# Order of the last but one macro step in three edge layers of a graph network: sums and weighings ahead of, the segment-maximum chain behind, the wait for the last gathered rows

## The chip, the cores and the metric

The kernel runs on one core of one Trainium2 chip. The metric is the device time of one execution in microseconds (us). Three runs of the kernel before gave 6529.5, 6526.99 and 6525.01 us, median 6526.99.

## What is computed

The input is a graph with 6250 nodes of 256 features and 200000 edges, sorted by their destination. Three graph attention layers follow each other (two of a first block, one of a second), each with 8 heads of 32 channels. The reference of a layer, cut to what matters:

```python
xp = (x @ W).reshape(-1, 8, 32)
alpha = a_src[src] + a_dst[dst] + a_edge          # no a_edge in the third layer
alpha = leaky_relu(alpha, 0.2)
m = segment_max(alpha, dst)
ex = exp(alpha - m[dst])
out = segment_sum(xp[src] * ex[:, :, None], dst) / segment_sum(ex, dst)
```

After the second layer come a residual and a layer norm; after the third a residual product, a layer norm, a feed-forward net of width 1024 with gelu and a last layer norm.

## The kernel before

**Tiling.** Nodes lie in 49 windows of 128. Edges are cut in blocks of 128; two blocks that end in the same window are a step, eight steps a macro step M. A layer has 830 steps, thus 104 macro steps, M = 0 to 103, of which the last (M = 103) has only six steps, twelve blocks. The function `edges` is run three times, for layer l = 0, 1, 2, with a barrier of all engines in between.

**Engines.** Each engine has a program of its own, written out by hand, and they meet at semaphores only. In an engine's program the order is the order of the text, so a wait holds up all that stands behind it.

- GpSimd (POOL) gathers the source rows of each block from DRAM by an indirect DMA (line 885) into one of three buffers `gbuf`. The rows of M wait for the sums of M - 3.
- ScalarE (ACT) makes the one-hot matrices (lines 900 to 919) and, in `exponentials(M+1)` (lines 925 to 929), the exponentials that the macro step M+1 starts from. In its `body(M)` of layer 1, `node_normal` (lines 946 and 948) for a finished window stands ahead of `exponentials(M+1)`; it waits for `node_scale` of VectorE. In layer 2 four `gelus` (line 1029) and `front_turned` (line 1019) stand ahead of `exponentials(M+1)`.
- TensorE (PE) multiplies one-hot matrix and weighted rows, one `sums(M, s)` per step (line 1126: two products of 128x128 by 128x264, each recorded as two instructions), and does the transposes and small products of the chain: `turn_logits` (1132), `move_ends` (1136), `move_carries` (1140, 1141), `turn_maxima` (1145). In layer 2 the feed-forward products (`ups`, line 1198; `downs`, lines 1208 and 1214) are spread over the same body in four calls `products(0)` to `products(3)`.
- VectorE (DVE) weighs the gathered rows with the exponentials, four blocks at a time, in `quarter(0)` to `quarter(3)` (line 1311), adds each step's sum to the accumulator (`add`, line 1322) and does the elementwise part of the chain for the macro step M+1.

**The chain for M+1.** In the body of M, VectorE runs `add_sources(M+1)` (line 1336, it waits for all gathered rows of M+1; then 1341), `tile_maxima` (1348 to 1350), `carries` (1359 to 1367), `maxima` (1373 to 1377) and `differences` (1386, 1387, and 1390 in layer 2). Between each two of them TensorE turns or moves the result. ScalarE's `exponentials(M+1)` wait for `differences`, and the macro step M+1 starts from these.

**The order in the body.** `to(e)` issues the sums (on TensorE) or adds (on VectorE) up to step e of the eight. VectorE's order before is: quarters 0 and 1, `rescale`, work for a finished window (`node_begin`, or in layer 2 `node_scale`, `last_scale`, `front_maxima`), `add_sources` with `to(1)` inside, quarter 2, `to(2)`, `tile_maxima`, `to(3)`, quarter 3, `to(4)`, `carries`, in layer 1 `node_scale`, `to(5)`, `maxima`, `to(6)`, `to(7)`, `differences`, in layer 1 `node_sum`, `to(8)`. TensorE's order before is: `to(2)`, `turn_logits`, `products(0)`, `to(4)`, `move_ends`, `front_turn`, `products(1)`, `to(6)`, `move_carries`, in layer 0 `node_turn`, `products(2)`, `to(7)`, `turn_maxima`, `products(3)`, `to(8)`, in layer 1 `node_turn`, then the logits of M+2. So the chain of M+1 and the sums of M are interleaved.

At M = 102 the window finished last but one (number 47) is begun, the feed-forward half `ups(22, 4)` to `ups(22, 7)` is due in layer 2, and `front_turn(46)`. Window 48, the last, is complete after M = 103.

Of the kernel before, what the change touches and what calls it, by code (L numbers as in the profile page):

```python
# [26 lines left out]
S = G // J  # L27
# [6 lines left out]
MACROS = T // G  # L34
# [614 lines left out]
def edges(nc, sem, A, m, d, psum, l, out=None):  # L649
# [38 lines left out]
    with ExitStack() as ctx:  # L688
# [88 lines left out]
        with nc.Block() as block:  # L777
# [318 lines left out]
            def _(pe):  # L1096
# [122 lines left out]
                def body(M):  # L1219
                    begun = RANK_AFTER.get(M - 1)  # L1220
                    going = RANK_AFTER.get(M - 2)
                    turning = RANK_AFTER.get(M - 3) if l == 2 else None
                    k_up, up_half = UP_AT.get(M, (None, 0)) if l == 2 else (None, 0)
                    i_down = DOWN_AT.get(M) if l == 2 else None
                    live, more, ahead = M < MACROS, M + 1 < MACROS, M + 2 < MACROS
                    at, w = 0, []

                    def to(eighth):
                        nonlocal at
                        for s in range(at, min(eighth * S // 8, steps_of(M)) if live else 0):  # L1230
                            sums(M, s)
                        at = eighth * S // 8

                    def products(q):
                        if k_up is not None:
                            ups(k_up, 4 * up_half + q)
                        if i_down is not None:
                            downs(i_down, q)
                    if live:
                        pe.wait_ge(onehot_ready, M + 1)  # L1240
                        pe.wait_ge(den_ready, M + 1)
                    to(2)
                    if ahead:
                        w += windows_of(ENG.PE, M + 2, 0)
                    if more:
                        turn_logits(M + 1)
                    if going is not None and l < 2:
                        node_project(going)
                    products(0)
                    to(4)  # L1250
                    if ahead:
                        w += windows_of(ENG.PE, M + 2, 1)
                    if more:
                        move_ends(M + 1)
                    if turning is not None:
                        front_turn(turning)
                    products(1)
                    to(6)
                    if ahead:
                        w += windows_of(ENG.PE, M + 2, 2)  # L1260
                    if more:
                        move_carries(M + 1)
                    if begun is not None and l == 0:
                        node_turn(begun)
                    products(2)
                    to(7)
                    if ahead:
                        w += windows_of(ENG.PE, M + 2, 3)
                    if more:
                        turn_maxima(M + 1)  # L1270
                    if going is not None and l == 1:
                        node_residual(going)
                    products(3)
                    to(8)
                    if begun is not None and l == 1:
                        node_turn(begun)
                    if M == 0 and l == 2:
                        fold_bias()
                    if ahead:
                        if turning is not None:  # L1280
                            pe.wait_ge(o_t_ready, turning + 1)
                        logits(M + 2, w)
# [14 lines left out]
            def _(dve):  # L1297
# [221 lines left out]
                def body(M, ns, w):  # L1519
                    live, more = M < MACROS, M + 1 < MACROS  # L1520
                    begun = RANK_AFTER.get(M - 1)
                    going = RANK_AFTER.get(M - 2)
                    turning = RANK_AFTER.get(M - 3) if l == 2 else None
                    i_sum = SUM_AT.get(M) if l == 2 else None
                    k_out = OUT_AT.get(M) if l == 2 else None
                    w_next = []
                    at = 0

                    def to(eighth):
                        nonlocal at  # L1530
                        for s in range(at, min(eighth * S // 8, steps_of(M)) if live else 0):
                            add(M, s, w)
                        at = eighth * S // 8

                    def quarter(q):
                        nonlocal w_next
                        if live:
                            weigh(M, q)
                        if more:
                            w_next += windows_of(ENG.DVE, M + 1, q)  # L1540
                    quarter(0)
                    quarter(1)
                    if live:
                        rescale(M, w)
                    if turning is not None:
                        node_scale(turning)
                    if k_out is not None:
                        last_scale(k_out)
                    if i_sum is not None:
                        last_sums(i_sum)  # L1550
                    if begun is not None:
                        ns[begun] = node_window(ENG.DVE, begun)
                        if l < 2:
                            node_begin(begun, ns[begun])
                        else:
                            front_maxima(begun, ns[begun])
                    if more:
                        add_sources(M + 1, lambda: to(1))
                    quarter(2)
                    to(2)  # L1560
                    if more:
                        tile_maxima(M + 1)
                    to(3)
                    quarter(3)
                    to(4)
                    if more:
                        carries(M + 1)
                    if begun is not None and l == 1:
                        node_scale(begun)
                    if going is not None and l == 2:  # L1570
                        front_rows(going, ns[going])
                    to(5)
                    if more:
                        maxima(M + 1)
                    to(6)
                    if going is not None and l < 2:
                        node_logits(going, ns[going])
                    to(7)
                    if more:
                        differences(M + 1)  # L1580
                    if begun is not None and l == 1:
                        node_sum(begun)
                    to(8)
                    if M == 0 and l == 2:
                        fold()
                    return w_next
# [51 lines left out]
```

## Time and profile before

| | before |
|---|---|
| median of three runs | 6526.99 us |
| profiled execution | 6524.61 us |
| its span | 6522.9 us |
| granted TensorE clock, mean | 0.843 |
| PE busy | 5056.1 us (78%) |
| DVE busy | 4365.1 us (67%) |
| ACT busy | 4205.7 us (64%) |
| POOL busy | 4763.3 us (73%) |

The profiled execution took 6524.61 us, of which 6522.9 are the span from the first to the last instruction. Times in the rows are microseconds from the start of the span. Layer 0 ends at some 2217 us, layer 1 at some 4352 us, layer 2 with the span.
### The profile page before, as it was taken

The page shows a single profiled execution, that of the slowest core. Times are in us where ns is not written, and L with a number is a line of the kernel's source. Part 1 is how long each engine was busy: PE and PEld are TensorE (multiplying, and loading weights), DVE is VectorE, ACT ScalarE, POOL GpSimd, SP SyncE. Part 2 cuts the span into 40 slices and gives each one's busy share as a digit, 9 for nine tenths or more (in the row PEclk, how much of TensorE's full clock was granted, in tenths as well). Part 3 has the DMA queues.
Part 4 walks back from the last instruction along what each step waited for, and adds up shares of the span by engine and source line. Part 5 has one row for each costly group of instructions (what it writes and reads, how often), then busy time and mean ns, then how long its engine had stood idle before and what let it go on. Part 6 is the DMA issues. An engine that isn't in the chain of part 4 may idle for free. (4 is left out here: it accounts for less than half of the span.)

```text
span 6522.9 us, 133922 instructions
## 1 busy us (share of the span) xinstructions
PE 5056.1 (78%) x31567; PEld 3773.0 (58%) x31567; DVE 4365.1 (67%) x11863; ACT 4205.7 (64%) x8284; POOL 4763.3 (73%) x5032
## 2 busy tenths in 40 slices
PE   6777777777777578887888787867888888888887
PEld 5555555555555455555555555545666666666666
DVE  4666666666666567666666667656777777777675
ACT  4655555555555566666666666655777777777776
POOL 4777777777777577777777777757777777777773
PEclk7888888888888788888888888877998989899899
DMA  7655555555555455555555555544555555555553
GB/s 198 167 148 148 148 151 149 148 148 147 149 151 149 118 149 161 159 158 159 155 155 158 161 159 155 157 129 139 149 151 151 154 150 151 149 152 149 149 151 89
DMA packets 511991, 981.10 MB, mean 150 GB/s; under 512 B 131078, under 2 KB 311087, under 8 KB 511258
## 3 DMA queue, kind: packets, MB, share of 16 engines
q0 software_dynamic: 240240, 675.80, 37.5%
q1 hardware_dynamic: 271018, 296.73, 14.7%
q8 instruction: 313, 5.13, 0.3%
q14 instruction: 420, 3.44, 0.2%
HBM read 924.87 MB, written 47.15 MB: 149 GB/s over the span
## 5 line engine op out<-in xcount | busy, mean ns | idle before, releaser
L885 POOL DMA_INDIRECT gbuf_e<-htab,src_t x4980 | 4734.1, 951 | 1615.4 <-issue 1454.5
L1126 PE MATMUL psum<-gbuf_e,onehot_e 128*128 128x264 f32 (+1 forms) x9960 | 3094.4, 458 | 25.7 <-DVE gbuf_e L1311 23.8
L1126 PEld LDWEIGHTS psum<-gbuf_e,onehot_e 128*128 128x128 f32 x9960 | 2156.8, 226 | 479.7 <-issue 29.6
L1311 DVE TENSOR_TENSOR gbuf_e<-gbuf_e,psum 128x1024 f32<-128x1024 f32 x1248 | 1495.4, 1216 | 206.1 <-ACT psum L925 188.4
L900 ACT ACTIVATE onehot_e<-iota,nd_t 128x128 f32<-128x128 f32 x4992 | 1500.4, 388 | 54.6 <-PE psum L1126 54.1
L1322 DVE TENSOR_TENSOR acc<-acc,psum 128x264 f32 (+1 forms) x2490 | 1062.1, 427 | 596.8 <-PE psum L1126 531.6
L1132 PE MATMUL psum<-ident,alpha_e 128*128 128x128 f32 x312 | 129.3, 414 | 980.1 <-DVE alpha_e L1341 979.9
L1113 PE MATMUL psum<-a_dst,onehot_t_e 128*128 x14976 | 786.6, 170 | 118.1 <-ACT onehot_t_e L919 56.4
L1113 PEld LDWEIGHTS psum<-a_dst,onehot_t_e 128*128 128x128 bf16 x14976 | 697.5, 99 | 244.1 <-issue 140.3
L925 ACT ACTIVATE psum<-dif_e 128x128 f32<-128x128 f32 x312 | 87.1, 279 | 1148.0 <-DVE dif_e L1386 1095.4
L915 ACT ACTIVATE onehot_t_e<-dl_e,pidx 128x2048 bf16<-128x2048 bf16 x312 | 621.4, 1992 | 244.7 <-DMA dl_e<-nd_dram 244.7
L1132 PEld LDWEIGHTS psum<-ident,alpha_e 128*128 128x128 f32 x312 | 52.8, 169 | 1128.5 <-DVE alpha_e L1341 1125.8
L1336 DVE TENSOR_TENSOR alpha_e<-psum,gbuf_e 128x128 f32<-128x128 f32 x312 | 116.3, 373 | 734.9 <-DMA gbuf_e<-htab,src_t 734.0
L906 ACT ACTIVATE onehot_e<-onehot_e 128x2048 f32<-128x2048 f32 x312 | 595.9, 1910 | 9.9
L919 ACT ACTIVATE onehot_t_e<-onehot_t_e 128x2048 bf16<-128x2048 bf16 x312 | 595.6, 1909 | 8.5
L973 ACT ACTIVATE row_e<-psum 128x264 f32<-128x264 f32 x98 | 38.3, 390 | 392.8 <-PE psum L1161 392.7
L1145 PE MATMUL psum<-ident,mx_e 128*128 128x128 f32 x312 | 100.9, 324 | 175.8 <-DVE mx_e L1377 175.0
L1198 PE MATMUL psum<-o_t_e,w_e 128*128 128x256 f32 (+1 forms) x800 | 220.3, 402 | 3.6 <-ACT g_e L1029 3.5
L1214 PE MATMUL psum<-w_e,g_e 128*128 128x256 f32 x784 | 218.9, 406 | 0.0
L1145 PEld LDWEIGHTS psum<-ident,mx_e 128*128 128x128 f32 x312 | 43.9, 141 | 288.0 <-DVE mx_e L1377 284.6
L1109 PE MATMUL psum<-webd,ea_e 128*128 128x64 f32 x832 | 164.3, 281 | 48.2 <-ACT onehot_t_e L919 19.1
L1161 PE MATMUL psum<-wx,h_t_e 128*128 128x272 f32 x392 | 185.6, 622 | 0.7 <-ACT h_t_e L957 0.7
(255 smaller groups left out, 4801.5 us busy)
## 6 DMA issues: line engine op xcount, KB each, us to landing
dl_e<-nd_dram SPq DMA_DIRECT2D x312, 512.0 KB
gbuf_e<-htab,src_t POOLq DMA_INDIRECT x4980
ea_e<-in_ea_b SPq DMA_DIRECT2D x1664, 16.0 KB
link_e<-link_dram SPq DMA_DIRECT2D x312, 64.5 KB
htab<-row_e SPq DMA_DIRECT2D x98, 132.0 KB
link_dram<-link SPq DMA_DIRECT2D x13, 516.0 KB, 7.3
htab<-acc SPq DMA_DIRECT2D x25, 264.0 KB
own_row_e<-htab SPq DMA_DIRECT2D x49, 132.0 KB
```

The source lines that it names most:

```text
L885: pool.indirect_dma_start(out=gbuf[:, M % SLOTS, t, 0:ROW], out_offset=None, in_=d["htab"][l], in_offset=bass.IndirectOffsetOnAxis(ap=m["s ...
L900: last = X.activation(onehot[:, M % 2, t, :], m["iota"][:, :], ACT.Abs, bias=m["nd_t"][:, at:at + 1])
L906: X.activation(onehot[:, M % 2, :, :], onehot[:, M % 2, :, :], ACT.Relu, bias=1.0, scale=-1.0).then_inc(onehot_ready, 1)
L915: n = ch.inc(X.activation(onehot_t[:, b, :, :], dl[:, :, :], ACT.Abs, bias=m["pidx"][:, 0:1]))
L919: X.activation(onehot_t[:, b, :, :], onehot_t[:, b, :, :], ACT.Relu, bias=1.0, scale=-1.0).then_inc(onehot_t_ready, 1)
L1113: last = X.matmul(psA[:, t * H:(t + 1) * H], onehot_t[:, b, t, :], a3[:, bass.ds(w[t // J], 1), q, :].rearrange("p o h -> p (o h)"), start ...
L1126: last = X.matmul(psM[:, step % banks, 0:W], onehot[:, M % 2, t + j, :], gbuf[:, M % SLOTS, t + j, :], start=j == 0, stop=j == J - 1)
L1161: last = X.matmul(psN[:, 0:ROW + H], h_t[:, k, :], m["wx"][l + 1][:, k, :], start=k == 0 and l == 0, stop=k == KT - 1)
L1198: last = X.matmul(psum[:, pair_bank[c % 2], 0:n], w1[:, kk, c * P:(c + 1) * P], o_t[:, k % 2, kk, 0:n], start=kk == 0, stop=kk == KT - 1)
L1214: last = X.matmul(psum[:, pair_bank[b], 0:F], g[:, c, b * P:(b + 1) * P], w2[:, c, :], start=False, stop=c == FT - 1)
L1311: V.tensor_tensor(rows, rows, exP[:, t, :].unsqueeze(3).to_broadcast([P, 4, H, C]), ALU.mult).then_inc(weighted, 1)
L1322: V.tensor_tensor(acc_of(w[s]), acc_of(w[s]), psM[:, step % banks, 0:W], ALU.add).then_inc(added, 1)
```

## The change

In the body of M = 102 (`final`) both programs take another order. TensorE: `to(4)`, `products(0)`, `to(6)`, `products(1)`, `turn_logits`, `to(7)`, `move_ends`, `to(8)`, `move_carries`, `turn_maxima`, and the other parts of the body (`node_turn`, `front_turn`, `products(2)`, `products(3)`) behind. VectorE: after the work for a finished window quarter 2, `to(2)`, quarter 3, `to(5)`, `add_sources` with `to(6)` inside, `tile_maxima`, `to(7)`, `carries`, `to(8)`, `maxima`, `differences`, and behind these `node_scale` and `node_sum` of layer 1 and `front_rows` of layer 2. ScalarE, POOL and the DMA queues of SyncE keep their programs. In the last macro step (M = 103) a `to(8)` is added behind `to(6)` on VectorE.

```diff
 # TensorE, body(M)
-                        at = eighth * S // 8
+                        at = max(at, eighth * S // 8)
...
+                    final = M + 2 == MACROS
+                    if final:
+                        to(4)
+                        products(0)
+                        to(6)
+                        products(1)
+                        turn_logits(M + 1)
+                        to(7)
+                        move_ends(M + 1)
+                        to(8)
+                        move_carries(M + 1)
+                        turn_maxima(M + 1)
+                    more = more and not final
                     to(2)
...
-                    products(0)
+                    if not final:
+                        products(0)
...
-                    products(1)
+                    if not final:
+                        products(1)
 # VectorE, body(M)
-                        at = eighth * S // 8
+                        at = max(at, eighth * S // 8)
...
+                    final = M + 2 == MACROS
+                    if final:
+                        quarter(2)
+                        to(2)
+                        quarter(3)
+                        to(5)
+                        add_sources(M + 1, lambda: to(6))
+                        tile_maxima(M + 1)
+                        to(7)
+                        carries(M + 1)
+                        to(8)
+                        maxima(M + 1)
+                        differences(M + 1)
+                    more = more and not final
                     if more:
                         add_sources(M + 1, lambda: to(1))
-                    quarter(2)
+                    if not final:
+                        quarter(2)
...
-                    quarter(3)
+                    if not final:
+                        quarter(3)
...
                     to(6)
+                    if M + 1 == MACROS:
+                        to(8)
```

## Rows read from the trace of the kernel before

**Rows 1.** Timeline, POOL: a last gather of M = 102, last gathers of three layers

```profile
2167.32 0.95 POOL L885 DMA_INDIRECT gbuf_e<-htab,src_t  x1 [0.30 <-issue]
...
2182.32 0.95 POOL L885 DMA_INDIRECT gbuf_e<-htab,src_t  x1 [0.30 <-issue]
...
4301.83 0.94 POOL L885 DMA_INDIRECT gbuf_e<-htab,src_t  x1 [0.30 <-issue]
...
6439.52 0.95 POOL L885 DMA_INDIRECT gbuf_e<-htab,src_t  x1 [0.30 <-issue]
```

**Rows 2.** Timeline, DVE, layer 0: M = 101, 102, 103; start, duration, instruction, [idle before <-releaser]

```profile
2170.19 0.38 DVE L1336 TENSOR_TENSOR alpha_e<-psum,gbuf_e 128x128 f32<-128x128 f32 x1 [6.49 <-DMA gbuf_e<-htab,src_t]
...
2187.95 0.37 DVE L1336 TENSOR_TENSOR alpha_e<-psum,gbuf_e 128x128 f32<-128x128 f32 x1
...
2197.93 0.28 DVE L1386 TENSOR_TENSOR dif_e<-alpha_e,psum 128x128 f32<-128x128 f32 x1
...
2198.48 0.43 DVE L1322 TENSOR_TENSOR acc<-acc,psum 128x264 f32 x1 [0.20 <-PE psum L1126]
2198.83 2.34 DVE L1311 TENSOR_TENSOR gbuf_e<-gbuf_e,psum 128x1024 f32<-128x1024 f32 x2
...
2202.69 0.42 DVE L1322 TENSOR_TENSOR acc<-acc,psum 128x264 f32 x1
2203.32 0.43 DVE L1322 TENSOR_TENSOR acc<-acc,psum 128x264 f32 x1 [0.21 <-DVE acc L1322]
```

**Rows 3.** Timeline, DVE, layer 1, body of M = 102

```profile
4312.56 0.38 DVE L1336 TENSOR_TENSOR alpha_e<-psum,gbuf_e 128x128 f32<-128x128 f32 x1
...
4319.09 0.23 DVE L1420 TENSOR_SCALAR nmr_e<-rstd_e,mv_e 128x2 f32<-128x2 f32 x1
...
4323.38 0.28 DVE L1386 TENSOR_TENSOR dif_e<-alpha_e,psum 128x128 f32<-128x128 f32 x1
...
4324.32 2.35 DVE L1311 TENSOR_TENSOR gbuf_e<-gbuf_e,psum 128x1024 f32<-128x1024 f32 x2
```

**Rows 4.** Timeline, DVE, layer 2, body of M = 102

```profile
6453.51 0.36 DVE L1336 TENSOR_TENSOR alpha_e<-psum,gbuf_e 128x128 f32<-128x128 f32 x1
...
6466.45 2.35 DVE L1311 TENSOR_TENSOR gbuf_e<-gbuf_e,psum 128x1024 f32<-128x1024 f32 x2 [0.74 <-ACT psum L925]
```

**Rows 5.** Timeline, DVE, layer 2, chain of M = 0 with nothing beside it

```profile
4377.17 0.36 DVE L1336 TENSOR_TENSOR alpha_e<-psum,gbuf_e 128x128 f32<-128x128 f32 x1 [23.52 <-DMA gbuf_e<-htab,src_t]
...
4383.87 0.29 DVE L1386 TENSOR_TENSOR dif_e<-alpha_e,psum 128x128 f32<-128x128 f32 x1 [0.57 <-PE psum L1145]
```

**Rows 6.** Timeline, ACT, layer 1, body of M = 102

```profile
4319.36 0.60 ACT L946 ACTIVATE x_e<-y_e,nmr_e,rstd_e 128x256 f32<-128x256 f32 x1 [4.79 <-DVE nmr_e L1420]
...
4320.47 1.28 ACT L925 ACT_TABLE_LOAD   x1
```

**Rows 7.** Timeline, ACT, layer 2, body of M = 102

```profile
6464.24 0.47 ACT L1029 ACTIVATE g_e<-psum,fb1n_e 128x256 f32<-128x256 f32 x1
6464.74 1.28 ACT L1001 ACT_TABLE_LOAD   x1
...
6466.15 0.26 ACT L925 ACTIVATE psum<-dif_e 128x128 f32<-128x128 f32 x1
```

**Rows 8.** Timeline, PE, layer 2, body of M = 102: one `ups` call

```profile
6463.18 1.03 PE L1198 MATMUL psum<-o_t_e,w_e 128*128 128x256 f32 x4
```

**Rows 9.** Busy time of stretches: length, PE, PEld, DVE, ACT, POOL, granted clock, DMA

```profile
2165.03:2171.16 6.13, 0.00 (x0) 0.00 (x0) 0.97 (x4) 3.10 (x6) 4.61 (x6) 0.81 0.40 110
2171.16:2175.60 4.44, 4.44 (x11) 3.46 (x12) 2.49 (x6) 2.11 (x2) 3.53 (x4) 0.50 0.49 135
...
2186.00:2192.60 6.60, 5.47 (x14) 3.47 (x12) 5.48 (x14) 4.53 (x10) 0.00 (x0) 0.50 0.00 0
...
6449.60:6452.60 3.00, 3.00 (x11) 2.27 (x9) 2.19 (x9) 2.98 (x11) 0.00 (x0) 0.51 0.00 0
6465.10:6467.90 2.80, 0.02 (x1) 0.01 (x1) 1.89 (x3) 2.76 (x6) 0.00 (x0) 1.00 0.14 49
```

**Rows 10.** Busy time of stretches: layer 0, line 1336 of M = 102 to its end

```profile
2187.95:2198.83 10.88, 9.13 (x34) 6.29 (x34) 9.11 (x28) 3.16 (x8) 0.00 (x0) 0.78 0.00 0
```

## The prediction

> **What bounds the kernel now.** I began with the timeline of POOL. In mid-layer it issues gathers back to back, one each 1.25 us (0.95 us and 0.30 us between, [rows 1]), sixteen to a macro step, 20 us; VectorE then stands idle at line 1336 until the rows have landed, 6.49 us at 2170.19 [rows 2]. So for almost a whole layer the gathers set the pace. The change touches one body per layer only, M = 102, so the question is whether the wait for the gathers is still there in that body. The last gather of the rows that line 1336 awaits at 2170.19 was issued at 2167.32: 2.87 us from issue to use [rows 1, 2]. The last gather of layer 0 was issued at 2182.32; with the same 2.87 us its rows are there at 2185.2. Line 1336 of M = 103's chain runs at 2187.95, with no idle time before it [rows 2]. In layer 1 the rows are there at 4301.83 + 2.87 = 4304.7 and line 1336 runs at 4312.56 [rows 1, 3]; in layer 2 at 6442.4, against 6453.51 [rows 1, 4]. M = 103 has only twelve gathers, and the window work ahead of line 1336 takes VectorE's time, so the rows are 2.8, 7.9 and 11.1 us early. **There is no wait for the last gathered rows that sums could fill.** What bounds this body is VectorE's own queue and the chain: of the 10.88 us from line 1336 to the end of the body in layer 0, VectorE is busy 9.11 [rows 10]. The most that any reordering could win is the other 1.77 us.
>
> **The change, part by part.** I count from T0, the start of line 1336 before: 2187.95, 4312.56, 6453.51 [rows 2 to 4]. All ahead of it is unchanged.
>
> Moved ahead of line 1336: two weighings and five adds. The second of a pair of weighings starts 2.34 - 1.22 = 1.12 us after the first; an add behind an add starts 0.63 later (it waits for the one before, 2203.32 - 2202.69); other work behind an add starts 0.35 later (2198.83 - 2198.48) [rows 2]. So weighing 1.12, adds 0.63 + 0.35, weighing 1.12, adds 0.63 + 0.63 + 0.35: 4.8 us. TensorE keeps up: steps 0 to 3 need only quarters 0 and 1.
>
> The chain, now nearly bare: in layer 2's M = 0 it stands alone, 6.70 us from line 1336 to line 1386 (4383.87 - 4377.17, [rows 5]). That is at the low clock with TensorE stopped and started four times; at the full clock I take up to 0.8 off (estimate). The three adds within it fit in its waits for all but about 0.3 us. So 6.2 to 7.0; I take 6.5. Line 1386 then comes at T0 + 11.3 (11.0 to 11.8).
>
> *Layer 0.* Before, line 1386 came at T0 + 9.98, and the first weighing of M = 103 0.90 later, with an add between [rows 2]. After, only the exponential is between, 0.30 for it [rows 7, 4] after the 0.28 of line 1386 and a hand-over, 0.6 in all. 11.3 + 0.6 against 10.88: **+1.0** (0.7 to 1.5).
>
> *Layer 1.* Line 1386 before: T0 + 10.82, the weighing at T0 + 11.76 [rows 3]. Here the move of `node_scale` behind `differences` counts, because ScalarE's program keeps `node_normal` ahead of the exponentials. Before, ScalarE had it and the table load done by 4321.75, while the chain went on [rows 6]; it was hidden at no cost. After, it follows: line 1386 with the three small instructions up to 1420, 0.7 (0.28 and 0.23 are the outer two [rows 3]); both normalizations up to the start of the table load 1.11 (4320.47 - 4319.36); the load 1.28 [rows 6]; exponential and hand-over 0.35. That is 3.45 behind line 1386, where it was 0.94. 11.3 + 3.45 against 11.76: **+3.0** (2.7 to 3.5).
>
> The load is taken at the 1.28 us of its row [rows 6]. In layer 2 the one at 6464.74 starts 0.03 us after the gelu has ended, and the next work follows its end [rows 7]. The Trainium skill, ScalarE: Activation LUTs, section What ACT_TABLE_LOAD costs, gives about as much for the load and a drain of ~1380 ns beside it; the trace shows the load and no such drain. By that figure the sum would be 1.4 us higher.
>
> *Layer 2.* `products(0)` and `products(1)` now lie ahead of `turn_logits`. One `ups` call is 1.03 us [rows 8]; the second holds the turn up by some 0.5. Line 1386 comes at T0 + 11.8. Behind `turn_maxima` come `front_turn` and `ups` 6 (about 1.1 past line 1386), then on ScalarE, which keeps its order, gelu, `front_turned` (0.8 together), and the fourth gelu, table load, factor up to the exponentials, 1.91 (6466.15 - 6464.24, [rows 7]), and 0.30 to the weighing. T0 + 15.9 against 12.94 (6466.45 - 6453.51, [rows 4]): **+3.0** (2.5 to 3.6).
>
> *TensorE's clock.* The full clock held across 2.80 us without work (6465.10, [rows 9]) and was lost in 6.13 us (2165.03, [rows 9]). After, TensorE has, between the last sum of M = 102 and the first of M = 103, only transposes and small products: 4.8 us in layer 0, about 7.5 in layer 1, and 3.7 idle in layer 2 after 2 us of `ups`. I expect the clock to fall in layers 0 and 1, and in layer 2 at even odds. What a fall costs is read from stretches at 0.50: work of 3.00, 4.44 and 5.47 us was done there [rows 9], which at the full clock is half. So 1.5, 2.2 or 2.7 us, and TensorE's sums are in line in M = 103. With 2.1 for each: 4.2 + 1.05 = **+5.2** (0 to 8.1). The Trainium skill, TensorE: Matmul & The Clock Gate, section Why this matters for your kernels, warns of gaps in TensorE's work between bursts; the rows agree, and the change makes such a gap.
>
> *At nothing.* The added `to(8)` at M = 103: that step has six steps, all issued by `to(6)`. The `max` in `at`: only keeps the counter. Register loads of the quarters keep their number. `front_rows` and `node_sum` run while VectorE awaits the exponentials. POOL has finished; SyncE's stores shift with their producers. `node_turn` has its result needed only after two sums of M = 103. What gives cover here is the wait for the exponentials; gone, `node_sum` would add 0.4.
>
> Each delay passes on whole: layer 0 and 1 end in a barrier behind the last window's serial work, and layer 2's tail is one queue on TensorE and ScalarE. **Sum:** 1.0 + 3.0 + 3.0 + 5.2 = 12.2, say 12.5 with a few unseen hand-overs. The profiled execution, 6524.6, becomes 6537; it lies 2.4 under the median of the runs shown, so the forecast against that median is 6527.0 + 12.5 = **6539.5 us**. A measurement of this kernel tells 0.2%, 13 us, from no change; the forecast lies just inside.
>
> **Rivals.**
> - *Slower by more than 0.2%.* Clock loss over 6 us in all: the clock falls in all three layers and each fall costs 2.1 to 2.7, or it falls within the chain, which then takes 7.0. 7.0 + 6.3 = 13.3 up to 8.6 + 8.1 = 16.7: 6540 to 6544. For it: gaps of 4.8 and 7.5 us. Against: 2.80 us was held, and one stretch at the low clock was 3 us only. It decides from 13.05 - 7.0 = 6 us of clock loss.
> - *The clock holds* in at least two layers: 7 to 9.5, 6534 to 6536.5, still no change. For it: the chain's small products keep TensorE from being idle.
> - *The drain is real*: after `node_normal` ScalarE waits as long again as its 1.28 us load [rows 6]. In layer 2 the load was exposed before too. 12.5 + 1.3 = 13.8, 6541. Against: 0.03 us before the load at 6464.74. The Trainium skill, ScalarE: Activation LUTs, section What ACT_TABLE_LOAD costs, has such a drain.
> - *Faster, as the order intends*: the rows are late and the wait of some 6.5 us [rows 2] is filled in each layer, -19.5, 6507. Against: no idle time in front of line 1336 in any of the three bodies. It would decide if rows landed over 5 us later than the 2.87 us that I read.
> - *It does nothing*: not possible as a whole, since the order changes on both engines; only the added `to(8)` is empty.
>
> **The numbers.** Forecast 0.40; slower by clock 0.40; clock holds 0.13; drain 0.03; faster 0.04. So faster 0.04, within 0.2% 0.53, slower 0.43. The range: lowest 7 us of chain without clock loss less some us for the spread of runs, 6531.5; highest 16.7 and the same spread, 6546.
>
> **What would show it.** In the changed profile: line 1336 of M = 103 some 4.8 us later than T0 in each layer, without idle time ahead of it from a DMA; 6.2 to 7.0 us from there to line 1386; in layer 1, lines 1419, 946, 948 and a table load between lines 1386 and 925; in layer 2, the table load for `front_factors` starting near 6467.6; granted clock 0.50 for 3 to 5 us at the start of M = 103 in layers 0 and 1. The prediction is wrong if line 1336 shows a wait for gathered rows, if the weighing of M = 103 comes earlier than before in any layer, or if the ends of the layers shift by less than the weighings do.

## The result and the profile after

The changed kernel took 6543.33 us, median of 9 runs (6538.56 to 6552.43), the kernel before on the same chip 6525.01 us, median of 9 (6521.23 to 6529.95). The ratio is 1.0025 with a 95% interval of 1.0017 to 1.0033: slower by 18.3 us in the medians, where 12.5 had been forecast. The time lies within the range, 6531.5 to 6546, but past the 0.2% within which the forecast stood: of the cases it is the first rival, slower through the clock.

| | before | after |
|---|---|---|
| profiled execution, span | 6522.9 us | 6541.7 us |
| granted TensorE clock, mean | 0.843 | 0.840 |
| PE busy | 5056.1 us | 5086.0 us |
| DVE busy | 4365.1 us | 4363.5 us |
| ACT busy | 4205.7 us | 4206.4 us |
| POOL busy | 4763.3 us | 4761.9 us |

Three engines do the same work in the same time; TensorE's busy time is 30 us longer at the same count of instructions. TensorE's costliest line on the two pages, before and after (busy time and mean of one, then the idle time before and its releaser), has nearly all of that:

```profile
L1126 PE MATMUL psum<-gbuf_e,onehot_e 128*128 128x264 f32 (+1 forms) x9960 | 3094.4, 458 | 25.7 <-DVE gbuf_e L1311 23.8
...
L1126 PE MATMUL psum<-gbuf_e,onehot_e 128*128 128x264 f32 (+1 forms) x9960 | 3124.0, 461 | 29.1 <-DVE gbuf_e L1326 25.5
```

Only a third of it comes from the changed stretches: from the first weighing of M = 102 to the last add of M = 103, over the three layers, TensorE is busy 67.9 us before and 78.3 after. The rest lies outside them, where executions of one kernel differ as well: a second profile of the kernel before has 5071.9 us, two more of the changed kernel 5069.1 and 5069.4.

Line numbers of VectorE grow by 15 in the changed kernel: 1311 is 1326, 1322 is 1337, 1336 is 1351, 1386 is 1401. The timeline of VectorE in layer 0, answering to [rows 2] (start, duration, instruction, idle before):

```profile
2184.30 1.21 DVE L1326 TENSOR_TENSOR gbuf_e<-gbuf_e,psum 128x1024 f32<-128x1024 f32 x1
...
2189.18 0.37 DVE L1351 TENSOR_TENSOR alpha_e<-psum,gbuf_e 128x128 f32<-128x128 f32 x1
...
2193.77 0.43 DVE L1337 TENSOR_TENSOR acc<-acc,psum 128x264 f32 x1 [0.92 <-PE psum L1126]
...
2196.62 0.29 DVE L1401 TENSOR_TENSOR dif_e<-alpha_e,psum 128x128 f32<-128x128 f32 x1 [0.57 <-PE psum L1145]
...
2197.26 2.35 DVE L1326 TENSOR_TENSOR gbuf_e<-gbuf_e,psum 128x1024 f32<-128x1024 f32 x2 [0.27 <-ACT psum L925]
```

T0, the end of the window work, is 2184.30 here. Line 1351 stands 4.88 later (4.8 was worked out), and as before with no idle time ahead of it: there was no wait to fill. From there to line 1401 took 7.44 us, and the add at 2193.77 stood 0.92 for a sum that TensorE made at the low clock (0.50 from 2192.00 to 2199.00, in the table of stretches below).

In layer 1, answering to [rows 3] and [rows 6], VectorE:

```profile
4318.06 0.37 DVE L1351 TENSOR_TENSOR alpha_e<-psum,gbuf_e 128x128 f32<-128x128 f32 x1
...
4324.68 0.29 DVE L1401 TENSOR_TENSOR dif_e<-alpha_e,psum 128x128 f32<-128x128 f32 x1 [0.42 <-PE psum L1145]
...
4325.15 0.23 DVE L1435 TENSOR_SCALAR nmr_e<-rstd_e,mv_e 128x2 f32<-128x2 f32 x1
...
4328.13 2.35 DVE L1326 TENSOR_TENSOR gbuf_e<-gbuf_e,psum 128x1024 f32<-128x1024 f32 x2 [1.66 <-ACT psum L925]
```

and ScalarE:

```profile
4325.41 0.60 ACT L946 ACTIVATE x_e<-y_e,nmr_e,rstd_e 128x256 f32<-128x256 f32 x1 [10.24 <-DVE nmr_e L1435]
4325.92 0.58 ACT L948 ACTIVATE h_in_e<-y_e,nmr_e,rstd_e 128x256 f32<-128x256 f32 x1
4326.52 1.28 ACT L925 ACT_TABLE_LOAD   x1
4327.81 0.28 ACT L925 ACTIVATE psum<-dif_e 128x128 f32<-128x128 f32 x1
```

The first weighing of M = 103 comes 4328.13 - 4324.68 = 3.45 us behind line 1401, the figure of the prediction to the hundredth: ScalarE waited 10.24 us for `node_scale`, then did both normalizations and the table load with the exponentials' input long ready. The load starts 0.02 us behind line 948's end and the exponential follows the load at once; there is no second pause beside it.

In layer 2, answering to [rows 7], ScalarE:

```profile
6478.23 0.47 ACT L1029 ACTIVATE g_e<-psum,fb1n_e 128x256 f32<-128x256 f32 x1 [0.96 <-PE psum L1198]
6478.72 1.28 ACT L1001 ACT_TABLE_LOAD   x1
...
6480.14 0.26 ACT L925 ACTIVATE psum<-dif_e 128x128 f32<-128x128 f32 x1
```

VectorE's line 1401 is at 6475.10, so the exponentials start 5.0 us behind it; the last gelu waited 0.96 for an `ups` that ran at the low clock (0.55 on average from line 1401 to the weighing). The busy time of stretches of the changed kernel (length, PE, PEld, DVE, ACT, POOL, granted clock, DMA), first a part of layer 0's chain with the exponentials, then from the first weighing of M = 103 to its last add in layers 0, 1, 2:

```profile
2192.00:2199.00 7.00, 3.73 (x12) 2.38 (x11) 4.65 (x14) 1.12 (x5) 0.00 (x0) 0.50 0.00 0
...
2197.26:2207.16 9.90, 8.20 (x28) 6.45 (x28) 7.01 (x11) 1.19 (x5) 0.00 (x0) 0.75 0.04 14
4328.13:4341.61 13.48, 11.86 (x30) 8.21 (x30) 7.01 (x10) 0.95 (x4) 0.00 (x0) 0.60 0.03 11
6480.43:6494.23 13.80, 12.32 (x50) 10.34 (x51) 10.04 (x22) 1.80 (x4) 0.00 (x0) 0.80 0.06 14
```

The same stretches of the kernel before, layers 1 and 0:

```profile
4324.32:4333.36 9.04, 7.34 (x30) 5.45 (x30) 7.01 (x11) 0.64 (x4) 0.00 (x0) 1.00 0.09 30
2198.83:2207.01 8.18, 6.50 (x28) 5.24 (x28) 7.00 (x11) 0.92 (x5) 0.00 (x0) 1.00 0.05 17
```

In layer 1 thirty TensorE instructions took 7.34 us at clock 1.00 and 11.86 at 0.60, VectorE's work 7.01 both times. The stretch grew by 4.4 us.

**How the profiles are compared.** The long stretches ahead of M = 102 differ between any two executions: in layer 0 T0 lay at 2187.95 and 2187.11 in two profiles of the kernel before, at 2184.30, 2186.35 and 2188.11 in three of the changed one. So I count each layer from its first weighing of M = 102, which the change leaves alone (2183.44, 4306.19 and 6447.90 in the first profile of before). Three sections follow: to the first weighing of M = 103, on to its last add, on to the end of the layer (of the span in layer 2). All are in us and are differences of rows of the timeline.

| profile | to the weighing, layers 0, 1, 2 | on to the last add | on to the end | sum |
|---|---|---|---|---|
| before | 15.4, 18.1, 18.6 | 8.2, 9.0, 11.8 | 11.2, 20.0, 44.6 | 156.9 |
| before2 | 14.5, 17.0, 18.6 | 9.7, 10.7, 11.8 | 10.2, 20.0, 47.5 | 160.0 |
| after | 17.5, 21.3, 22.9 | 9.9, 13.5, 13.8 | 11.2, 20.0, 47.5 | 177.6 |
| again | 17.6, 22.2, 22.9 | 9.8, 10.5, 13.8 | 10.3, 20.0, 47.4 | 174.4 |
| changed2 | 16.3, 21.0, 21.4 | 11.0, 10.7, 14.6 | 11.2, 20.0, 45.7 | 171.9 |

Means: before 158.5, changed 174.6, **16.2 us more**. To the weighing it is 2.2, 3.9 and 3.9 more (10.0), on to the last add 1.3, 1.7 and 2.2 (5.2), and 0.9 behind that, which is no more than the same section of one kernel varies (44.6 and 47.5 in layer 2 before). The first pair of profiles, 18.8 apart, has 20.7 in these sections and -1.9 ahead of them. The kernel before is not free of the low clock either: from the first weighing of M = 103 to its last add the granted clock was 1.00 in every layer of the first profile, but 0.82 and 0.84 in layers 0 and 1 of `before2`. In the three profiles of the changed kernel it was under 1.00 in every layer, 0.60 to 0.80.

### The profile page after: what moved, and what is told of

Read it like the earlier page. It is cut to its first block and busy times, and to the rows that moved or that the text cites. A ratio compares the mean times of both kernels' runs of the same rounds, so it can differ in the third digit from the quotient of the medians.

```text
span 6541.7 us, 133922 instructions
## 1 busy us (share of the span) xinstructions
PE 5086.0 (78%) x31567; PEld 3790.0 (58%) x31567; DVE 4363.5 (67%) x11863; ACT 4206.4 (64%) x8284; POOL 4761.9 (73%) x5032
## 5 line engine op out<-in xcount | busy, mean ns | idle before, releaser
L1126 PE MATMUL psum<-gbuf_e,onehot_e 128*128 128x264 f32 (+1 forms) x9960 | 3124.0, 461 | 29.1 <-DVE gbuf_e L1326 25.5
L1109 PE MATMUL psum<-webd,ea_e 128*128 128x64 f32 x832 | 163.3, 280 | 46.8 <-issue 18.5
```

What stands on the lines that cost most here:

```text
L1126: last = X.matmul(psM[:, step % banks, 0:W], onehot[:, M % 2, t + j, :], gbuf[:, M % SLOTS, t + j, :], start=j == 0, stop=j == J - 1)
```

## The experiments

**The two kernels once more.** `again` and `changed2` are the changed kernel, `before2` the kernel before, with no edit.

> The changed kernel once more, for a second profile. Intervals are counted from T0, the end of the window work ahead of the chain in M = 102, to the first weighing of M = 103 and to the last add of M = 103. Theory (exposed chain, parts behind it, lost clock): the intervals to the weighing come back within 1 us of 13.0, 15.0 and 17.3 in layers 0, 1, 2; the ones to the last add vary by up to 2.5 us each, since where the clock falls varies. Rival (the loss is spread over the layers by chance): the three intervals do not repeat, or layers differ in length by as much ahead of T0 as behind it and with a sign that makes up the 18 us.

> The kernel before, for a second profile. T0 to the first weighing of M = 103 comes back within 0.5 us of 10.9, 11.8 and 12.9 in layers 0, 1, 2, and T0 to the end of the layer, summed over the layers, within 4 us of 140.4. The stretches ahead of T0 may differ by some 20 us from the first profile. The rival, that the change's cost is chance, needs this sum to come near the 158 to 161 of the changed kernel.

> The changed kernel with more rounds, beside the kernel before on the same chip. Theory: the stretches behind T0 cost 17 to 21 us, so the ratio is 1.0025 to 1.0032. Rival (the layers' long stretches ahead of T0 moved too, by chance or by the build): the ratio is under 1.0015 while the stretches behind T0 are as long as before.

`changed2` against the kernel before on its chip: 6542.78 to 6523.91 us, ratio 1.0031 (1.0019 to 1.0043), as its theory had it. `again` and `before2` are one execution each, 6538.45 and 6532.49 us. The chip of `again` is slower and scatters more (the kernel before has 6543.74 us there, median of 25, 6530.96 to 6551.51), so this one execution says nothing on the ratio.

The table holds the sections. `again` took 13.1, 15.8 and 17.3 us from T0 to the weighing, within 1 us of the first profile as expected; `changed2` took 11.7, 14.6 and 15.8, up to 1.5 less. What varies is where the clock falls, inside the chain or behind it. Layer 0 from line 1351 to line 1401, in the first profile and in `changed2`:

```profile
2189.18:2196.62 7.44, 4.77 (x18) 3.23 (x18) 4.85 (x18) 0.00 (x0) 0.00 (x0) 0.69 0.00 0
...
2192.98:2199.21 6.23, 3.52 (x18) 2.35 (x18) 4.86 (x19) 0.00 (x0) 0.00 (x0) 1.00 0.00 0
```

The instructions are the same; at clock 1.00 they took 6.23 us (6.23 in layer 1 of `changed2` too), with the fall inside 7.44, and 7.61 in layer 0 of `again`. In the first profile the clock fell at some 2192.0, though TensorE's longest idle time in the chain up to there was 1.64 us.

The kernel before varies as well: `before2` reached the weighing 0.9 and 1.1 us sooner than `before` in layers 0 and 1, more than the 0.5 expected, and its sum from T0 on, 143.5, is within the 4 us of 140.4 expected. No profile of before comes near one of the changed kernel in its sum. The loss is not chance. The sections of `changed2`, though, are 13.4 us above the mean of before, where 17 to 21 were expected and its runs show 18.9: some us of the loss have no place in the sections.

**One part alone: the weighings.** `weigh_only` is the kernel before with quarters 2 and 3 ahead of `add_sources` at M = 102 on VectorE; sums, adds and TensorE's program stay.

```diff
+                    final = M + 2 == MACROS
+                    if final:
+                        quarter(2)
+                        quarter(3)
                     if more:
                         add_sources(M + 1, lambda: to(1))
-                    quarter(2)
+                    if not final:
+                        quarter(2)
...
-                    quarter(3)
+                    if not final:
+                        quarter(3)
```

> The kernel before with one part of the change: quarters 2 and 3 ahead of add_sources at M = 102, sums and adds in their old places, TensorE's program untouched. Theory: the chain starts 2.3 us later, but its waits are still filled by the adds; the weighing of M = 103 comes 0.3 to 1.5 us later than before in layers 0 and 1, and the clock holds in M = 103, so T0 to the last add grows by less than 2 us in each. Rival (any later start of the chain costs its whole delay): 2.3 us later in each layer.

Ratio 1.0012 (1.0003 to 1.0022). The sections to the weighing are 18.2, 19.3 and 22.2: against the means of before 3.3, 1.7 and 3.6 more, though the chain began only 2.3 later. In layers 0 and 2 that is above theory and rival, in layer 1 between them, and in layer 0 the clock did not hold in M = 103 (0.83). TensorE's timeline in layer 0 shows why:

```profile
2191.17 0.48 PE L1132 MATMUL psum<-ident,alpha_e 128*128 128x128 f32 x1 [3.58 <-DVE alpha_e L1341]
2191.44 3.73 PE L1126 MATMUL psum<-gbuf_e,onehot_e 128*128 128x264 f32 x8
```

`turn_logits` stands ahead of the sums of steps 2 and 3 in TensorE's order. It waited 3.58 us for the later chain, the sums behind it ran at the low clock (0.50 from 2191.17 to 2195.17), and VectorE's adds waited for them. In layers 1 and 2 the same wait was 4.62 and 3.50 us. A part of the loss is thus the late start of the chain itself: the sum of the sections is 166.1, 7.6 us above the mean of before, about half of the whole.

**The opposite move.** `chain_first` is the kernel before with `add_sources` of M = 103 ahead of the window work on VectorE.

```diff
+                    final = M + 2 == MACROS
+                    if final:
+                        add_sources(M + 1, lambda: to(1))
                     if turning is not None:
                         node_scale(turning)
...
-                    if more:
+                    if more and not final:
                         add_sources(M + 1, lambda: to(1))
```

> The kernel before with the opposite move: at M = 102 VectorE issues add_sources of M = 103 ahead of the window work, since the rows are early. Theory: the window work then lies in the chain's waits and only VectorE's idle time in that body, 1.8 us a layer at most, can be won: from the first weighing of M = 102 to the first of M = 103 falls by 0.5 to 1.5 us a layer, the time by 0 to 5 us. Rival (VectorE's queue is the bound, not the chain): no change within 0.5 us a layer.

Ratio 0.9998 (0.9989 to 1.0007): no change. The chain began 2.1, 5.0 and 4.2 us ahead of the end of the window work, so the rows were there; the sections to the weighing are 14.1, 17.1 and 18.8, against the means of before 0.9 and 0.5 sooner and 0.2 later. The rival held in the main: what bounds this body is VectorE's queue, not the start of the chain.

**The three costs mended one by one.** `scale_early` puts `node_scale` of layer 1 back into the chain:

```diff
                         carries(M + 1)
+                        if begun is not None and l == 1:
+                            node_scale(begun)
                         to(8)
...
-                    if begun is not None and l == 1:
+                    if begun is not None and l == 1 and not final:
                         node_scale(begun)
```

> The changed kernel with node_scale of window 47 in layer 1 put back into the chain, behind carries. Theory: ScalarE can normalize and load its table while the chain goes on, so in layer 1 the first weighing of M = 103 comes 0.6 to 0.9 us after line 1386's instruction instead of 3.45, the interval from T0 falls from 15.0 to about 12.5, layers 0 and 2 stay; the time is 2.5 to 4 us below the changed kernel. Rival (only the clock matters): the interval from T0 to the last add in layer 1 stays within 1 us of 28.5, since the clock is lost all the same.

ScalarE's timeline of layer 1, M = 102:

```profile
4324.55 0.60 ACT L946 ACTIVATE x_e<-y_e,nmr_e,rstd_e 128x256 f32<-128x256 f32 x1 [6.98 <-DVE nmr_e L1435]
...
4325.66 1.28 ACT L925 ACT_TABLE_LOAD   x1
4328.50 0.28 ACT L925 ACTIVATE psum<-dif_e 128x128 f32<-128x128 f32 x1 [1.56 <-DVE dif_e L1401]
```

Now ScalarE waits 1.56 us for line 1401 and no longer the reverse; the weighing follows that line after 0.64 us instead of 3.45, and the section to it is 19.6, against 21.0 to 22.2 (the chain itself took 7.71, at a mean clock of 0.63). But the next section took 13.45 us. Its row shows the clock:

```profile
4328.82:4342.27 13.45, 11.84 (x30) 8.18 (x30) 7.01 (x11) 0.95 (x4) 0.00 (x0) 0.60 0.06 20
```

Layer 1 as a whole gained nothing: 33.1 us from the weighing of M = 102 to the last add, against 31.7 to 34.8. That is what the rival says, though not its number: from T0 to the last add it is 26.7 us, within the 25.3 to 28.5 of the changed kernel's three profiles, not within 1 us of 28.5. Against the kernel before on its chip, the slower one of `again`, the ratio is 1.0019 (1.0009 to 1.0029). `ups_early` and `warm` ran on that chip too, and the changed kernel has no series of runs there, so the times of these three are not set against it; their sections are.

`ups_early` moves the feed-forward parts of layer 2 on TensorE:

```diff
                         to(8)
                         move_carries(M + 1)
+                        if turning is not None:
+                            front_turn(turning)
+                        products(2)
                         turn_maxima(M + 1)
+                        products(3)
```

(and guards their old places with `not final`).

> The changed kernel with front_turn and products(2) put between move_carries and turn_maxima and products(3) right behind turn_maxima, in layer 2 alone of effect. Theory: ScalarE has the third gelu and front_turned done before the chain ends, and the first weighing of M = 103 in layer 2 comes about 2.3 us earlier, 15.0 from T0 instead of 17.3; layers 0 and 1 unchanged. Rival: the products delay turn_maxima by as much as they save, and the interval stays within 0.5 us of 17.3.

Ratio 1.0014 (1.0004 to 1.0023). In layer 2 the section to the weighing is 20.4 against 21.4 to 22.9, a gain of 1.1 to 2.6, and the last add comes 2.3 to 2.9 us sooner. The theory held: the weighing comes 14.8 us behind T0, where 15.0 was expected instead of 17.3. More than half of the gain is clock, since against `changed2`, where no `ups` ran at the low clock, it is 1.1.

`warm` gives TensorE idle products, whose result nobody reads:

```diff
+                def warm(n):
+                    for _ in range(2 * n):
+                        X.matmul(psM[:, (MACROS - 1) * S % banks, 0:P], m["ident"][:, :], m["iota"][:, :])
...
                         move_carries(M + 1)
+                        warm(2)
                         turn_maxima(M + 1)
...
+                    if M + 2 == MACROS:
+                        warm((3, 7, 5)[l])
                     if M == 0 and l == 2:
                         fold_bias()
```

> The changed kernel with idle products of 128x128 by 128x128 on TensorE, whose result nobody reads: 4 between move_carries and turn_maxima, and 6, 14 and 10 (layers 0, 1, 2) at the end of the body of M = 102. Theory: the granted clock is 1.00 through M = 103 in all three layers, T0 to the last add falls from 22.9 to about 20.5 in layer 0, from 28.5 to about 24.5 in layer 1, from 31.1 to about 29 in layer 2, 8 us in all less what the idle products themselves hold up. Rival (the chain alone makes the loss): the clock holds but the intervals fall by less than 1 us each.

Ratio 1.0009 (1.0000 to 1.0019). The stretches from the first weighing of M = 103 to the last add, layers 0, 1, 2:

```profile
2201.24:2209.44 8.20, 7.38 (x36) 5.93 (x35) 7.01 (x10) 1.20 (x5) 0.00 (x0) 1.00 0.05 16
4334.79:4346.72 11.93, 11.70 (x54) 9.78 (x53) 7.10 (x10) 0.95 (x4) 0.00 (x0) 0.84 0.04 13
6485.26:6497.10 11.84, 10.36 (x51) 8.99 (x52) 10.06 (x22) 1.80 (x4) 0.00 (x0) 1.00 0.07 20
```

In layers 0 and 2 the clock stayed at 1.00 and the section went from 9.8 to 11.0 down to 8.2, and from 13.8 to 14.6 down to 11.8, which are the values of the first profile of before. In layer 1 it did not hold: the products stand behind `node_turn`, which waited 1.92 us for `node_normal`, so they could not fill that wait, and then held up the first sum of M = 103 by some 3 us (it stands 4.4 us behind the weighing, 1.5 in the first profile of the changed kernel). Idle products ahead of `node_turn` with `node_scale` late were not run. With `node_scale` early alone, as in `scale_early`, nothing keeps TensorE at work.

**All mends at once.** `mended` has the edits of `scale_early` and `ups_early` and idle products as in `warm`, but fewer: 4 ahead of `turn_maxima` in layers 0 and 1, and 6 at the end of the body in each layer.

> The changed kernel with all three mends: node_scale of layer 1 inside the chain, front_turn and products(2) ahead of turn_maxima and products(3) behind it in layer 2, and idle products on TensorE to hold the clock (4 ahead of turn_maxima in layers 0 and 1, 6 at the end of the body of M = 102). Theory: T0 to the weighing is 11.7, 12.4 and 14.8, to the last add about 20, 22 and 27.5, and the stretches behind T0 sum to 144 to 148 us: nearly all of the change's loss is given back, and nothing is won over the kernel before (ratio 1.000 to 1.002). Rival (the order has a gain of its own that the other costs hide): the sum falls under 138.

6533.07 against 6529.95 us, ratio 1.0007 (0.9998 to 1.0016). Its sections are 16.3, 18.5 and 20.4 to the weighing, 8.2, 9.0 and 13.5 to the last add, 161.7 in all (145.2 from T0), against 158.5 before and 174.6 changed. Layer 1 shows the interplay; this is the stretch that took 13.45 us in `scale_early`:

```profile
4327.53:4336.58 9.05, 8.23 (x38) 6.14 (x37) 7.01 (x12) 0.96 (x4) 0.00 (x0) 1.00 0.10 32
```

13 of the 16 us are given back; what stays is the section to the weighing, 1.3, 0.9 and 1.8 us longer than the means of before in layers 0, 1, 2, and 1.7 of clock in layer 2 (0.87 there, where the 14 products of `warm` held 1.00). No gain of the order itself shows beneath its costs: the rival wanted a sum under 138 from T0.

**Rows that are late.** `late_before` and `late_after` delay the last gather of each layer on POOL:

```diff
+                        if M + 1 == MACROS and t + 1 == J * steps_of(M):
+                            for i in range(40):
+                                pool.memset(idle[:, :], 0.0).then_inc(idled, 1)
+                                pool.wait_ge(idled, i + 1)
                         pool.indirect_dma_start(
```

> The kernel before, with 40 small fills of an unused tile on POOL ahead of the very last gather of each layer, some 12 to 16 us; nothing else changes. The last rows then land after T0, by some 10, 6 and 2 us in layers 0, 1, 2. Theory: VectorE stands at line 1336 until they land, with quarters 2 and 3 and all eight adds still to be done behind it, and from the landing to the last add of M = 103 takes about as long as from T0 to it now: 19.1, 20.8, 24.8 us. Rival (VectorE hides part of the wait): less than half the wait appears.

> The changed kernel with the same fills ahead of the last gather. Theory: with rows this late the order pays as intended: 4.8 us of weighings and adds lie in the wait, and from the landing to the first weighing of M = 103 takes 7.5 us in layer 0 against 10.9 with the order of before. Against late_before the time is 2 to 8 us lower in layer 0's stretch; in layers 1 and 2 the parts behind the chain on ScalarE take 3 us each back, so the whole is within 5 us of late_before. Rival (the new order loses whatever the rows do): it is 10 us or more above late_before.

The fills took 14.7 us. In layer 2 neither kernel waits for rows. In `late_before` VectorE waits at line 1336 (here 1342), 11.36 and 6.95 us in layers 0 and 1; in `late_after` (line 1357) it waits 7.67 and 4.62. Layer 0, `late_before`:

```profile
2201.24 0.38 DVE L1342 TENSOR_TENSOR alpha_e<-psum,gbuf_e 128x128 f32<-128x128 f32 x1 [11.36 <-DMA gbuf_e<-htab,src_t]
...
2210.69 0.28 DVE L1392 TENSOR_TENSOR dif_e<-alpha_e,psum 128x128 f32<-128x128 f32 x1
...
2211.59 2.35 DVE L1317 TENSOR_TENSOR gbuf_e<-gbuf_e,psum 128x1024 f32<-128x1024 f32 x2
```

and `late_after`:

```profile
2200.31 0.38 DVE L1357 TENSOR_TENSOR alpha_e<-psum,gbuf_e 128x128 f32<-128x128 f32 x1 [7.67 <-DMA gbuf_e<-htab,src_t]
...
2208.14 0.29 DVE L1407 TENSOR_TENSOR dif_e<-alpha_e,psum 128x128 f32<-128x128 f32 x1 [0.42 <-PE psum L1151]
...
2208.78 2.35 DVE L1332 TENSOR_TENSOR gbuf_e<-gbuf_e,psum 128x1024 f32<-128x1024 f32 x2 [0.27 <-ACT psum L931]
```

From the landing to the weighing the new order takes 8.47 us instead of 10.35: this is the gain that it was built for, 1.9 us. From the landing to the last add it takes 19.4 instead of 18.5: the clock, 0.72 on average between 2208 and 2220, takes it back. In layer 1, where `node_normal` is behind the chain as well, it is 11.9 against 11.0 to the weighing and 25.5 against 20.0 to the last add. In layer 2, without late rows, the new order takes 6.3 us more from the first weighing of M = 102 to the last add (36.7 against 30.4). The totals, of four executions each, are 6553.76 and 6555.66 us, not told apart by their intervals (1.0028 to 1.0059 and 1.0031 to 1.0062 against the kernel before). So even rows that land 11 to 13 us behind T0 in layer 0, and 7 to 10 in layer 1, make this order no faster.

## Why the prediction was right and where it was off

- *No wait for the last gathered rows.* Right in each profile: line 1351 of M = 103's chain never stood for a DMA, and the rows were there 1.9 us or more ahead of T0 in layer 0, more in the others. The two kernels with late rows show what it looks like when there is one. Of the step "for almost a whole layer the gathers set the pace" the trace shows less than the words say: in the profile of before 102 of 104 chains in layer 0 wait for rows at line 1336, but 62 in layer 1 and 17 in layer 2, 734 us in all.
- *The start of the chain 4.8 us after T0.* Measured 4.87 to 4.91 in layers 0 and 1, 5.1 to 5.5 in layer 2, where the add of step 4 waited for its sum behind `ups`. Right.
- *The chain, "I take 6.5", 6.2 to 7.0.* Measured 6.23 to 7.6. This term was mis-sized in layer 0: the bound of 7.0 came from the bare chain of M = 0 [rows 5], which has no sums in it. With the low clock the last sum but one is in the way too (1.92 us for it in the first profile, 1.16 in `changed2`; 0.92 of idle time on VectorE).
- *Layer 0, +1.0 to the weighing.* 2.2 in the means. 0.7 of the missing 1.2 is the longer chain of the changed kernel, 0.5 that one profile of before was taken for the kernel before: its line 1386 stood 9.98 behind T0, in `before2` 9.06. An estimate from one profile should have carried that 1 us as its own bound.
- *Layer 1, +3.0.* 3.9. The part behind line 1386, "3.45", was measured as 3.45; of the missing 0.9, 0.4 is the start and length of the chain (6.23 to 7.44 in the three profiles, "I take 6.5") and 0.5 the spread of the kernel before (the weighing at T0 + 11.76 in one profile, 10.66 in the other).
- *Layer 2, +3.0.* 3.9: in two of three profiles `ups` 6 and 7 ran at the low clock, and the exponentials started 5.0 us behind line 1401, not 3.8; in `changed2` it came out as worked out.
- *TensorE's clock, +5.2.* 5.2 in the means from the weighing to the last add. That agreement is partly luck: I had the fall at even odds in layer 2, and it happened in all three profiles and in all layers; and the sum has no fall in the kernel before, which had one in layers 0 and 1 of `before2`. The two errors cancel: against the first profile of before the three falls cost 2.0, 2.5 and 2.2 on average, 6.8 in all, near the 2.1 each of the sum, and 4.4 in one of them, layer 1 of the first profile (a mean clock of 0.60 over 13.48 us is some 10.8 us at the low level, an estimate, where the signs had 3 to 5). Where the clock fell ahead of the weighing it cost a further 0.4 to 1.5 us in that layer, which the sum put at nothing (it left it to the rival, "or it falls within the chain").
- *Passed on whole.* Right: 10.2 to 11.2 and 20.0 us from the last add to the end in layers 0 and 1 for both kernels.
- *The added `to(8)` at M = 103, the `max`, the registers, at nothing.* The number of instructions is the same on every engine (31567 on TensorE, 11863 on VectorE), and line 1401 to the weighing took 0.63 in layer 0, where 0.6 was worked out.

The sum was 12.2, called 12.5; the sections give 16.2 and the runs 18.3 us (11 to 22 by the interval). Of the 4 us between 12.2 and 16.2, 2.0 lie in the changed kernel ahead of the weighing (0.7, 0.4 and 0.9 in layers 0, 1, 2, mostly the low clock in the chain and in `ups`), 1.0 in taking one profile for the kernel before, and 0.9 behind the last add, with no cause shown. The 2 us between the sections and the runs are within the interval and have no place in the profiles. So the mechanism was right, and the size of the chain and of the clock in it was too small. The rival *slower by more than 0.2%* named what came, three falls of the clock and falls within the chain, at 13.3 to 16.7: the sections lie in that, the runs' median above it. It had the same chance as the forecast, 0.40. The table load at 4326.52 was 1.28 us, with 0.02 us ahead of it and 0.01 behind it. The Trainium skill (ScalarE: Activation LUTs, What ACT_TABLE_LOAD costs) has a drain beside each load; it does not show here. With its gaps filled, `warm` held 1.00 in layers 0 and 2 and took 1.6 to 2.8 us off each section. The Trainium skill (TensorE: Matmul & The Clock Gate, Why this matters for your kernels) warns of gaps without work between bursts of products, and these runs agree. The fall at 2192.0 came with no idle time over 1.64 us in the chain ahead of it, and no run here tells what brought it on.

What stays open: why the long stretches ahead of T0 vary by some 20 us between executions; how much of the 0.9 us behind the last add, nearly all of it in layer 2, belongs to the change; what made the clock fall inside the chain in some executions and behind it in others; and how the other half of the loss, beside the late start that `weigh_only` shows, divides between the moved adds and TensorE's own new order, which no run has alone.

## What to carry to other kernels

Ahead of filling a wait, look at the instance that is changed: in this kernel 181 of 312 chains waited for gathered rows, nearly all of them in layer 0, most in layer 1 and few in layer 2, and the one body that was reordered had no wait in any layer. Interleaved with the bulk work the chain cost little here; moving the bulk ahead laid it bare, and what had been hidden beside it (ScalarE's normalization and table load) or had lived on the bulk work (TensorE's clock) then added its own price. Mends for such costs can need each other: two of them gained nothing in layer 1 by themselves and 4 to 7 us together.

## What the runs showed that was not expected

A fall of TensorE's clock inside the chain of small dependent products lengthened the chain itself, from 6.23 to 7.44 or 7.61 us for the same instructions. Moving 2.3 us of weighings ahead of the chain, with nothing else, cost up to 3.6 us in a layer, since TensorE's sums stood behind the chain's first transpose, which waited 3.5 to 4.6 us. Idle products of 128x128 by 128x128 on TensorE kept the granted clock at 1.00 where they filled the gap ahead of M = 103: at no cost that shows in layer 1 of `mended`, which took 27.6 us from the weighing of M = 102 to the last add, as before (27.2 and 27.7). Behind an instruction that itself waits, in layer 1 of `warm`, they kept nothing up (0.84) and held the sums up by some 3 us; and with six of them in layer 2 of `mended` it was 0.87.
